# Transformer on eight cores: scores two units ahead, input norm in steps, expert and shared pieces reordered

## The edit

- Attention: the scores of unit i+2 are issued ahead of the values of unit i (before: i+1).
- Start: the constants load in two parts, x ahead of the weights; the norm of the input goes in steps among the value matmuls, which now follow the keys of each quarter; the zeros of the slots are written later.
- Projections: the residual's scale and row additions go from GpSimd to VectorE (scale and bias in one operation), and in the last stage to ScalarE; the spill of the residual takes it before the norm; the first blocks of the next stage are issued into the last steps of each projection.
- Experts: the shared weights are cast to bf16 into HBM once, ahead, and load from there through the SyncE queue, 1 MB to a piece; 8 A pieces and 4 B pieces of 256 columns for each half of the rows, one after every 2 blocks; two buffers of block rows, four of block outputs.

```diff
 ...
-    g["ws_g"] = t_("L1_ffn_Ws_gate")
-    g["ws_u"] = t_("L1_ffn_Ws_up")
-    g["ws_d"] = t_("L1_ffn_Ws_down")
+
+    sg = a_("L1_ffn_Ws_gate").reshape(8, 256, NC, 128).transpose(0, 3, 2, 1).reshape(8 * 128, 2048)
+    su = a_("L1_ffn_Ws_up").reshape(8, 256, NC, 128).transpose(0, 3, 2, 1).reshape(8 * 128, 2048)
+    g["ws_gu"] = np.ascontiguousarray(np.concatenate([sg, su], axis=1))
+    g["ws_d"] = np.ascontiguousarray(a_("L1_ffn_Ws_down").reshape(4, 256, 16, 128).transpose(0, 3, 2, 1).reshape(4 * 128, 4096))
 ...
+        self.wsgu = nc.dram_tensor("ws_gu_bf", [8 * 128, WS], BF16).ap()
+        self.wsd = nc.dram_tensor("ws_d_bf", [4 * 128, WS], BF16).ap()
 ...
-        XSL = place(80, "XSL", [128, 2 * D])
+        XSL = [place(80, "XSLa", [128, 2 * D]), place(44, "XSLb", [128, 2 * D])]
         XTS = place(84, "XTS", [128, NC * SB])
         HTS = place(88, "HTS", [128, 4 * SB])
         SG = place(90, "SG", [128, 2 * TQ])
-        YB = place(92, "YB", [128, 2 * TQ], F32)
+        YB = [place(92, "YBa", [128, TQ], F32), place(94, "YBb", [128, TQ], F32),
+              place(40, "YBc", [128, TQ], F32), place(42, "YBd", [128, TQ], F32)]
 ...
         def sp_pre(E):
             E.dma_start(out=tiles4(XRING[0][:, :]), in_=rows4(K.dx, 0)).then_inc(ld_x[0].sem, ld_x[0].tick("x", 16))
+            E.wait_ge(ld_x[0].sem, ld_x[0].at("x"))
             E.dma_start(out=tiles4(XRING[1][:, :]), in_=rows4(K.dx, 1)).then_inc(ld_x[1].sem, ld_x[1].tick("x", 16))
             for w in (2, 3):
                 E.wait_ge(ln_a.sem, ln_a.at("ln1", "nb", (w - 2) * 4 + 3))
                 E.dma_start(out=tiles4(XRING[w % 2][:, :]), in_=rows4(K.dx, w)).then_inc(ld_x[w].sem, ld_x[w].tick("x", 16))
+
+        def sp_zero(E):
             E.wait_ge(prep_v.sem, prep_v.at("zero"))
-            E.dma_start(out=K.xs.rearrange("(b p) d -> p b d", p=128),
-                        in_=ZERO[:, :].unsqueeze(1).to_broadcast([128, NB * SB // 128, D])).then_inc(xs_z.sem, xs_z.tick("z", 16))
+            for h in range(2):
+                E.dma_start(out=K.xs.rearrange("(b p) d -> p b d", p=128)[:, :, h * TQ:(h + 1) * TQ],
+                            in_=ZERO[:, :].unsqueeze(1).to_broadcast([128, NB * SB // 128, TQ])).then_inc(
+                    xs_z.sem, xs_z.tick("z", 16))
 ...
-        def dve_ln1(E, w):
-            E.wait_ge(ld_c.sem, ld_c.at("all"))
-            E.wait_ge(ld_x[w].sem, ld_x[w].at("x"))
-            for tt in range(w * 4, w * 4 + 6):
 ...
+        def dve_ln1(E, w, k):
+            tt = w * 4 + k
+            if k == 0:
+                E.wait_ge(ld_x[w].sem, ld_x[w].at("x"))
+            if k < 4:
+                dve_stats(E, "ln1", tt, x_in(tt))
+            if 0 < k < 5:
+                dve_shift(E, "ln1", tt - 1)
+            tt -= 2
+            if k >= 2 and tt % 2:
+                E.wait_ge(ln_t.sem, ln_t.at("ln1", tt))
+                for c in range(NC):
+                    E.tensor_scalar(XBC(c)[:, tt * 128:(tt + 1) * 128], ps_bf(7)[:, c * 128:(c + 1) * 128],
+                                    col("ln1_g", c), col("ln1_b", c), ALU.mult, ALU.add).then_inc(
+                        ln_2.sem, ln_2.tick(("ln1", tt)))
 ...
-        VG = [(h, tt) for h in range(2) for tt in range(16)]
-        VBANK = (0, 1, 2, 3, 6, 7)
+        VG = [(h, w * 4 + t) for w in range(NT) for h in range(2) for t in range(4)]
+        VBANK = (0, 1, 2, 3)
 ...
+        def pe_v(E, l, w):
+            if w == 0:
+                E.wait_ge(w_v.sem, w_v.at(l))
+            for j in range(w * 8, w * 8 + 8):
+                h, tt = VG[j]
+                b = VBANK[j % 4]
 ...
+                if l == 0 and w + 1 < NT and j % 8 < 6:
+                    pe_ln1(E, w + 1, j % 8)
 ...
+        def pool_cast_shared(E):
+            E.wait_ge(cv_d.sem, cv_d.n)
+            E.dma_start(out=K.wsgu[:, :], in_=dram["ws_gu"]).then_inc(cv_s.sem, cv_s.tick("s", 16))
+            E.dma_start(out=K.wsd[:, :], in_=dram["ws_d"]).then_inc(cv_s.sem, cv_s.tick("s", 16))
 ...
             scores(0)
+            scores(1)
             for i in range(len(UNITS)):
-                if i + 1 < len(UNITS):
-                    scores(i + 1)
+                if i + 2 < len(UNITS):
+                    scores(i + 2)
                 values(i)
 ...
+                if i in (NTT, NTT + 1):
+                    pe_block(E, 0, i - NTT)
 ...
-        def pool_proj0(E):
-            E.wait_ge(ld_p0.sem, ld_p0.at("r"))
-            for i in range(NTT + 3):
-                if i < NTT:
-                    E.wait_ge(ld_r[i // 4].sem, ld_r[i // 4].at(0))
-                    E.tensor_tensor(XR(i), XR(i), BBA[:, :], ALU.add).then_inc(pj_b.sem, pj_b.tick(i))
-                if i >= 3:
-                    pool_norm(E, "p0", i - 3, BBB[:, :])
+        def pool_add_rows(E):
+            E.wait_ge(ld_p0b.sem, ld_p0b.at("b"))
+            for i in range(NTT):
+                E.wait_ge(ld_r[i // 4].sem, ld_r[i // 4].at(0))
+                E.tensor_tensor(XR(i), XR(i), BBA[:, :], ALU.add).then_inc(pj_b.sem, pj_b.tick(i))
 ...
+        def dve_scaled(E, th, dh):
+            E.wait_ge(ld_b2.sem, ld_b2.at(th, dh))
+            for t in range(8):
+                tt = th * 8 + t
+                x = XR(tt)[:, dh * TQ:(dh + 1) * TQ]
+                E.wait_ge(ln_a.sem, ln_a.at("p0", "nb", tt))
+                E.scalar_tensor_tensor(x, x, lm("p0", tt, 2), B2H, ALU.mult, ALU.add).then_inc(
+                    f2_v.sem, f2_v.tick(("scaled", th, dh, t)))
+
         def dve_ffn2(E, th, dh, t):
             tt = th * 8 + t
             x = XR(tt)[:, dh * TQ:(dh + 1) * TQ]
             E.wait_ge(f2_pe.sem, f2_pe.at(th, dh, t))
-            E.wait_ge(ln_p.sem, ln_p.at("p0", "xr", tt))
+            E.wait_ge(f2_v.sem, f2_v.at("scaled", th, dh, t))
 ...
+        def sp_spill(E, w):
+            E.wait_ge(f2_v.sem, f2_v.at(w // 2, 1, (w % 2) * 4 + 3))
+            E.dma_start(out=rows4(K.xsp, w), in_=tiles4(XR4(w))).then_inc(sp_r[w].sem, sp_r[w].tick("s", 16))
 ...
+                if i in (NTT + 1, NTT + 2):
+                    pe_hidden_shared(E, ("A", 0, 0), i - NTT - 1, i - NTT)
 ...
+        def dve_scaled1(E, i):
+            E.wait_ge(ld_bp.sem, ld_bp.at("r"))
+            E.wait_ge(ld_r[i // 4].sem, ld_r[i // 4].at(1))
+            E.scalar_tensor_tensor(XR(i), XR(i), lm("f", i, 2), BPR[:, :], ALU.mult, ALU.add).then_inc(
+                pj_b.sem, pj_b.tick(("scaled", i)))
 ...
+        def act_rows1(E, tt):
+            E.activation(XR(tt), XR(tt), AF.Identity, scale=lm("p1", tt, 2), bias=lm("p1", tt, 3)).then_inc(
+                ln_a.sem, ln_a.tick(("p1", "xr", tt)))
 ...
-            out = [("A", 0, 0), ("A", 0, 1)]
-            for s in (("A", 0, 2), ("A", 0, 3), ("B", 0, 0), ("B", 0, 1), ("A", 1, 0), ("A", 1, 1), ("A", 1, 2), ("A", 1, 3)):
-                out += [("blk", j, 0) for j in itertools.islice(blocks, 4)] + [s]
-            return out + [("B", 1, 0), ("B", 1, 1)]
+            out = [("A", 0, q) for q in range(5)]
+            rest = [("A", 0, q) for q in range(5, 8)] + [("B", 0, q) for q in range(4)] + [("A", 1, q) for q in range(7)]
+            for s in rest:
+                out += [("blk", j, 0) for j in itertools.islice(blocks, 2)] + [s]
+            out += [("blk", j, 0) for j in blocks]
+            return out + [("A", 1, 7)] + [("B", 1, q) for q in range(4)]
 ...
+        def sp_shared(E, s):
             kind, th, q = s
-            dst, up = sw_place(s)
-            sem = w_shared(s)
-            if kind == "A":
-                E.dma_start(out=dst.rearrange("p (c n) -> p c n", c=NC),
-                            in_=dram["ws_g"].rearrange("(c p) n -> p c n", p=128)[:, :, q * TQ:(q + 1) * TQ]).then_inc(
-                    sem.sem, sem.tick(s, 16))
-                E.dma_start(out=up.rearrange("p (c n) -> p c n", c=NC),
-                            in_=dram["ws_u"].rearrange("(c p) n -> p c n", p=128)[:, :, q * TQ:(q + 1) * TQ]).then_inc(
-                    sem.sem, sem.tick(s, 16))
-            else:
-                E.dma_start(out=dst.rearrange("p (f n) -> p f n", f=16),
-                            in_=dram["ws_d"].rearrange("(f p) n -> p f n", p=128)[:, :, q * TQ:(q + 1) * TQ]).then_inc(
-                    sem.sem, sem.tick(s, 16))
+            k = SHARED.index(s)
+            if k == 0:
+                E.wait_ge(cv_s.sem, cv_s.at("s"))
+            elif k == 3:
+
+                E.wait_ge(pj_pe.sem, pj_pe.at(1, NTT - 1))
+            elif s in (("B", 1, 0), ("B", 1, 1)):
+                E.wait_ge(ex_d.sem, ex_d.at(NB - 1, 3))
+            elif s == ("B", 1, 2):
+                sh_end(E, ("A", 1, 7))
+            elif s == ("B", 1, 3):
+                sh_end(E, ("B", 1, 0))
+            elif k == 4:
+                sh_end(E, SHARED[0])
+            elif k > 4:
+                sh_end(E, SHARED[k - 1])
+            src = K.wsgu if kind == "A" else K.wsd
+            E.dma_start(out=sw_place(s)[:, :], in_=src[q * 128:(q + 1) * 128, :]).then_inc(
```

(152 more changed lines are left out.)

420 lines of the change are left out of this document (228 added, 192 removed).

## The program it belongs to

```python
x = L0_attn_x                                     # (8, 2048, 1024) f32, one row of 8 to a core
x = _layernorm(x + _L0_attn_ref(x, ...))          # attention, 16 heads of 64, causal
x = _layernorm(x + _L0_ffn_ref(x, ...))           # 1024 -> 4096 -> 1024
x = _layernorm(x + _L1_attn_ref(x, ...))          # attention with quantized k and v, LoRA
...  # and the mixture of experts below
# L0 attention:
h_in = layer_norm(x, ln1_g, ln1_b); q, k, v = split(h_in @ in_w.T)
k = (1.0 - s) * k + s * k_prev                    # smear along the sequence, per head
a = softmax(q @ k.T * D_HEAD ** (-0.5) + alibi + causal); o = a @ v
return layer_norm(o @ out_w.T, ln2_g, ln2_b)
# L0 FFN:
hidden = x @ W1 + b1
q = hidden + quantum_phase * w_imag * sin(theta + hidden * 0.1) * 0.1
return relu(q) @ W2 + b2
# L1 FFN: 16 experts, top 2, and a shared expert of 2048
gates = softmax(xt @ Wg.T); scores, inds = top_k(gates, 2); scores = scores / sum(scores)
h = silu(xt @ We_gate[e].T) * (xt @ We_up[e].T); y_e = h @ We_down[e].T   # 512 hidden
y = sum over the two chosen experts of scores * y_e
shared = silu(xt @ Ws_gate.T) * (xt @ Ws_up.T) @ Ws_down.T
y = y + sigmoid(xt @ Wsg.T) * shared
```

## The kernel as it stood

| | |
|---|---|
| measured time, median of 3 | 3179.26 us (3176.7 to 3278.36) |
| time of the profiled execution | 3162.23 us |
| its span, slowest core | 3160.7 us |
| PE busy | 2540.5 us (80%) |
| ACT / DVE / POOL busy | 1397.6 / 1292.3 / 512.1 us |
| PE waits for ACT XNB, 0 to 300 us | 82.6 us, 12 times |
| PE waits for DMA WS2L<-lb_p | 10.7 us, once |
| DMA, mean over the span | 115 GB/s; highest slices 244, 240, 239 GB/s |

### One profiled run, no edit

One profiled execution on the slowest core, in us unless ns is written; L12 is line 12 of the kernel. 1 busy time (PEld: TensorE's weight loads), 2 busy tenths in 40 slices (PEclk: granted clock), 3 DMA queues, 4 the chain that ended last, 5 costly groups with the idle time before them and its releaser, 6 DMA issues.

```text
span 3160.7 us, 42788 instructions; the slowest of 8 cores (3142.2 to 3160.7 us)
## 1 busy us (share of the span) xinstructions
PE 2540.5 (80%) x14596; PEld 1143.2 (36%) x14596; DVE 1292.3 (41%) x1864; ACT 1397.6 (44%) x2066; POOL 512.1 (16%) x324
## 2 busy tenths in 40 slices
PE   2798988886579999969987877695787778767885
PEld 1343332222234444423322222232454445444542
DVE  3536543225977077154664432252121112111237
ACT  4624677883367067065246778632111111111213
POOL 0000000004950000471000000056000000010131
PEclk9899999998889999989988999997998889888998
DMA  7988700004024554457873000204765756776687
GB/s 188 239 117 145 107 15 28 1 1 87 1 39 70 79 80 80 90 127 127 147 101 54 1 28 1 54 4 141 217 191 197 217 171 168 244 206 173 186 227 240
DMA packets 135359, 362.52 MB, mean 115 GB/s; under 512 B 10704, under 2 KB 68304, under 8 KB 125680
## 3 DMA queue, kind: packets, MB, share of 16 engines
q0 software_dynamic: 87968, 249.28, 39.0%
q1 hardware_dynamic: 45856, 109.24, 10.2%
q10 hardware_dynamic: 1328, 1.26, 0.1%
HBM read 411.89 MB, written 124.26 MB: 170 GB/s over the span
## 4 chain that ended last, share of the span: by engine, by line
PE 55%; DMA 13%; ACT 12%; DVE 9%; issue 6%; POOL 1%; another core or an unknown queue 1%; ACTq 1%; SPq 0%; DVEq 0%; POOLq 0%
PE ps L1251 7%; PE ps L1693 6%; DMA XSL<-x_by_slot 6%; PE ps L1267 6%; ACT PT L1021 5%; ACT PT L1016 5%; DMA y_by_slot<-YB 4%; PE ps L962 4%; PE ps L895 4%; PE ps L645 4%; PE ps L939 3%; PE ps L627 3%; PE ps L1839 3%; PE ps L969 2%; PE ps L1813 2%
## 5 line engine op out<-in xcount | busy, mean ns | idle before, releaser
L1016 ACT ACTIVATE PT<-ps,BIASC 128x512 bf16<-128x512 f32 (+3 forms) x640 | 355.6, 621 | 139.0 <-PE ps L949 67.0
L1021 ACT ACTIVATE PT<-ps,BIAP,KVC 128x1024 bf16<-128x1024 f32 (+1 forms) x320 | 332.2, 1073 | 124.0 <-PE ps L949 69.2
L962 PE MATMUL ps<-PT,ARV 128*64 128x512 bf16 (+3 forms) x1280 | 244.8, 371 | 155.2 <-ACT PT L1021 87.9
L1813 PE MATMUL ps<-XTS,WGU 128*128 128x256 bf16 x1984 | 240.8, 284 | 39.5 <-ACT SG L1707 31.8
L1707 ACT ACTIVATE SG<-ps 128x256 bf16<-128x256 f32 (+1 forms) x188 | 84.2, 456 | 404.5 <-PE ps L1813 187.4
L969 PE MATMUL ps<-PT,CONES 128*64 128x512 bf16 (+3 forms) x1280 | 240.3, 357 | 0.7
L939 PE MATMUL ps<-QW,ARK 64*128 64x512 bf16 (+3 forms) x1280 | 233.3, 361 | 2.6 <-DVE AUXR L1061 2.6
L1813 PEld LDWEIGHTS ps<-XTS,WGU 128*128 128x128 bf16 x1984 | 200.2, 102 | 81.6 <-issue 45.9
L1251 PE MATMUL ps<-XB,WBF 128*128 128x512 bf16 x1024 | 223.2, 381 | 1.2 <-DVE FR L1319 1.2
L1267 PE MATMUL ps<-WBF,HID 128*128 128x512 bf16 x1024 | 221.3, 379 | 0.0
L1113 DVE RECIPROCAL LC<-LC 128x512 f32<-128x512 f32 x64 | 214.6, 3353 | 6.6
(11 more groups left out here) (245 smaller groups left out, 3773.8 us busy)
## 6 DMA issues: line engine op xcount, KB each, us to landing
we_gu_bf<-we_gu POOLq DMA_DIRECT2D x16, 2048.0 KB, 19.1
WBF<-w_ff POOLq DMA_DIRECT2D x32, 1024.0 KB, 8.1
y_by_slot<-YB SPq DMA_DIRECT2D x124, 256.0 KB
we_d_bf<-we_d POOLq DMA_DIRECT2D x16, 1024.0 KB, 9.7
x_by_slot<-ZERO SPq DMA_DIRECT2D x1, 15872.0 KB, 56.2
XSL<-x_by_slot SPq DMA_DIRECT2D x31, 512.0 KB
WBKV<-w_qkv POOLq DMA_DIRECT2D x4, 2048.0 KB, 24.9
SW<-ws_g POOLq DMA_DIRECT2D x7, 1024.0 KB, 11.2
```

The costliest lines, as they stand in the source:

```text
L962: o = E.matmul(PS[4][hi * 64:hi * 64 + 64, f:TQ], ARV[:, kt * D + h * DH:kt * D + (h + 1) * DH], pt(i, hi)[:, f:TQ], start=kt == 0, stop=k ...
L1016: E.activation(pt(i, hi)[:, f:TQ], PS[b0 + hi][:, f:TQ], AF.Exp, scale=0.125, bias=BIASC[:, k:k + 1]).then_inc(at_e.sem, at_e.tick((l, i)))
L1021: E.activation(both(i)[:, :, f:TQ], PSALL[:, b0 * TQ:(b0 + 2) * TQ].rearrange("p (h q) -> p h q", h=2)[:, :, f:TQ], AF.Exp, scale=KVC[:, 4 ...
L1813: i = E.matmul(PS[b + k][:, 0:SB], WGU[:, o:o + 128], XTS[:, c * SB:(c + 1) * SB], start=c == 0, stop=c == NC - 1)
```

## Forecast, written ahead of the run

TensorE was taken as the limit, busy 2540.5 of 3160.7 us. Terms -85 -85 -40 -20 +8 +15, about -207 from 3179, gave 2972 us; 2990 was said because the clock may fall, range 2915 to 3080.

## Measured

Faster: a run takes 6.9% less time than it did.

The changed kernel takes 3010.03 us (median of 4, 2963.19 to 3102.43) against 3192.78 us for the kernel before in the same comparison. The ratio is 0.9314, 95% interval 0.9193 to 0.9434: 6.9% faster. The profiled execution took 2974.19 us; its slowest core is core 5, span 2972.5 us.

A forecast was written before the change was run, and what follows sets the result against it.

The forecast's parts named there:

- Attention: Attention stages: scores put ahead keep ScalarE's next unit ready, taking back 85 of 131.6 us of TensorE's waits for exponentials.
- Experts: Expert blocks: a second buffer for a block's rows loads them a block ahead, taking back 85 of 125.7 us of waits.
- 18 us in case the granted clock: Whole kernel: 2990 us said instead of the summed 2972, because the clock, 0.89 in the expert stage, may fall with more work.
- the single buffer of the down weights: Expert blocks: would start to show once the gaps are filled, so only 85 us, not all, is taken back.
- The 253 GB/s that filled gaps would ask for: Expert blocks, 2400 to 2800 us: 199 GB/s moved while TensorE works 315 of 400 us; filled gaps would need about 253.
- Start: First 300 us: norm steps among the values and zeros moved out of the crowded start take back 40 us.
- The longest of them: Start: TensorE's longest wait for an input norm's ScalarE step, 36.1 us, would mostly stay.
- Narrower shared output matmuls: Shared expert output in 256 columns: about 1024 x 121 ns against 512 x 226 ns, 8 us more.
- The 15 us for VectorE's new work: Residual's scale and add move from GpSimd to VectorE: about 15 us lost where VectorE then paces a row.
- The wait of 10.7 us for lb_p: TensorE's wait for lb_p, 10.7 us, goes; with the filled projection ends, counted as -20 us in the sum.

## Looking back

### Why the prediction was right, and where it wasn't

**The main cause.** The kernel got 6.9% faster because TensorE stopped waiting. The largest part is attention: issuing the scores of unit i+2 ahead of the values of unit i took 91 us out of its two stages. With the scores put back to one unit ahead, and nothing else changed, the two stages were 89 us longer (507 and 475 us against 466 and 428), the kernel took 3041 to 3052 us against 2963 to 2974, and TensorE waited 136 us for exponentials, against 61. Next come the experts with 75 us, the start with 30, and the first projection, the FFN and layer 1's norm, keys and values with some 21 (the second projection is in the experts' 75).

**The sum came out, in part by luck.** 2990 us was forecast, range 2915 to 3080; 3010.03 us was measured, and the kept runs are 2963 and 2974. The forecast sum was -207 us, the stages measured -217. Attention came out by its mechanism; the experts, the other large term, came out because gains and a loss that were not in the sum filled the place of one that did not come.

**Attention: right in mechanism and size.** Forecast -85 us from 131.6 us of waits, with TensorE setting the pace afterwards; measured -91. One reading in it was off: the 280 us of ScalarE's work in 480 came from a window that ended 196 us behind the attention. In the stage itself ScalarE worked 334 of 482 us and TensorE 373, so TensorE could still set the pace, by 40 us and not by 83.

**Experts: right size, wrong mechanism.** The forecast gave 85 us to a second buffer for the rows of a block, on the ground that TensorE waited 125.7 us for these rows and that they had one buffer. This step failed. TensorE still waits 129 us for them on the slowest core (108 us in the median of the cores, 68 before), and with the second buffer taken away the kernel took 2962 to 2975 us, the same time. The load of block j+1 stands in SyncE's program behind the four output writes of block j-1, and by then the single buffer was already free: the place of the load in the program set its start, and not the buffer. Moving the same load one block up in the program took 77 us more out (2884 to 2900 us), with no wait for the rows left. This could have been read from the trace before: the next rows' load goes out right behind SyncE's four output writes and 8 us after the buffer's last reader, as in this timeline of core 5:

```profile
...
2293.82 1.73 PE L1785 MATMUL ps<-CEYEB,XSL 128*128 128x128 bf16 x16 [3.69 <-DMA XSL<-x_by_slot]
...
2298.08 5.88 SPq L1862 DMA_DIRECT2D y_by_slot<-YB  x4
...
2304.04 0.46 SPq L1776 DMA_DIRECT2D XSL<-x_by_slot  x1
...
```

**What did speed up the experts.** The largest part that was measured is one that the forecast did not price: four buffers for the block outputs instead of two. Before, ScalarE stood 220 us (core 5) or 234 us (core 7) at an output buffer whose write to HBM had not landed, and its next SiLU came late, which held TensorE. With two buffers again the blocks took 738.0 us against 703.6, and ScalarE on core 7 waited 233 us again. TensorE's wait of 31.8 us for ScalarE's SiLU output (SG) stood in the trace before and was left out of the sum; on core 5 it was 67.4 us. Second, the shared weights: with those between the blocks cast on the way through GpSimd's queue again, the blocks took 728.4 us. These two are 34 and 25 us of the 93 us that the stage of the blocks gained; if they add, 34 us are left (finer pieces between the blocks, the clock) that no run takes apart. The stage around the routing, ahead of the blocks, gave 18 us back.

**The clock went the other way.** The forecast added 18 us in case the granted clock, 0.89 in the expert stage, fell with more work. It rose with fewer waits: on core 5, in the blocks, 0.88 before, 0.92 after the change, and 0.96 with the rows loaded earlier, and TensorE's busy time for the same stage went 622, 592 and 578 us (the last two with 256 matmuls more). The clock has two levels, 2.4 and 1.2 GHz (1.00 and 0.50 in these windows of core 5 after the change; length, busy of PE, PEld, DVE, ACT, POOL, clock, DMA, GB/s):

```profile
...
2295.10:2308.60 13.50, 9.95 (x77) 7.12 (x75) 3.08 (x6) 2.73 (x6) 1.89 (x2) 1.00 0.82 274
2308.80:2312.00 3.20, 2.73 (x19) 2.15 (x20) 0.69 (x1) 1.02 (x1) 0.00 (x0) 0.50 0.95 399
2312.20:2353.00 40.80, 36.42 (x302) 28.16 (x300) 10.72 (x21) 6.48 (x13) 3.77 (x4) 1.00 0.62 210
...
```

The lower level sets in at the end of TensorE's wait of 4.19 us for a block's rows (to 2309.27) and slows the block's turning and down matmuls: those of the down weights, 512 columns wide, last 379 ns in the median of this stage and up to 634 ns. On this core the clock fell 29 times in the stage before, 18 times after the change and 12 times with the rows loaded earlier, each time during or right behind a wait of TensorE. The Trainium skill, "TensorE: Matmul & The Clock Gate", section "What's actually happening", says that the gate follows how busy the array has been; the traces agree, and by that rule filled waits earn clock.

**Down weights.** The forecast had the single buffer of the down weights show once the rows came in time. In the changed kernel the rows don't, and the wait is 2.5 us; with the rows loaded earlier it is 51.4 us, with each gather starting 0.75 us after the buffer's last reader. The cause was right and waited behind another. The 253 GB/s that filled gaps would ask for, above any slice of the page before, were nearly reached: 247 GB/s over the whole stage.

**Start: 40 us forecast, 30 measured.** Of these, about 13 are the zeros: written at the start again, keys and values took 185.2 us against 169.1, and the first key matmul came 2.8 us earlier. On core 1 TensorE's waits for ScalarE's step of the input norm fell from 82.6 us to this:

```profile
...
PE ps L449 <- ACT XNB L442: 35.2, 9, 18.0
PE ps L631 <- DMA WBKV<-w_qkv: 15.8, 1, 15.8
...
```

The longest of them, which the forecast had mostly stay, fell from 36.1 to 18.0 us: VectorE's first statistics start at 12.7 us instead of 30.8, when they waited for the last small constant (SLP), whose load was issued at 5.2 us among those of x and the weights. Against it stands a new wait of 15.8 us for the key weights (WBKV), whose load now goes out at 13.2 us, behind the first rows of x, and not at 1.6. The norm in steps did not shorten keys and values beyond the zeros' part (170.2 before, 169.1 after): before, the norms of eight row tiles lay ahead of the first key matmul, and after the change those of four, so the work moved from one stage to the next.

**Costs and small terms.** Narrower shared output matmuls: 8 us forecast; 119.9 us after (71.7 + 33.4 + 14.8) against 118.1 before (88.5 + 29.6), so 2 us. The 15 us for VectorE's new work does not show: projection 0 with the FFN is 15 us shorter and layer 1's norm, keys and values 6 us. The wait of 10.7 us for lb_p went, as forecast, but one for the gate's weights (WG) stands near its place, 9.8 us on core 1 and 12.9 on core 5. Projection 1 with the first shared pieces is 33 us longer, 14.5 of them the moved piece. The other 18 show best on the half of the chip that is early there (core 5 before, core 1 after): TensorE's busy time grew by 16 us, and new are waits of 7.3 us for the first shared weights, 6.0 for VectorE's columns of XB and 3.6 for VectorE's routing step (RTB). What set them off no run shows.

**Open.** In projection 1 with the first shared pieces cores 4 to 7 took 221 to 232 us and cores 0 to 3 202 to 208; in the kernel before, and in the runs with the weights cast on the way and with the zeros at the start, cores 0 to 3 were the late ones. The late half holds a wait for a SiLU and one for nothing that the profile shows, 16.7 and 12.1 us on core 1 before, 19.7 and 13.0 on core 5 after. Which half is late moves the slowest core by some 25 us, and no run here tells why.

### What to carry to other kernels

A wait for a load says that the load landed late, not that its buffer was missing. Look up when the load was issued and what stood ahead of it in the program of the engine that issues it: a second buffer helps only if the issue also moves up. And an engine off the critical path (ScalarE, 44% busy) can still hold the critical one, when its work in program order stands behind a wait for a write.

### What the runs showed that was not expected

- A wait is worth less than it measures: with two output buffers TensorE waited 93 us more for ScalarE's results (median of the cores), but 69 us less for the rows, and the stage grew by only 34 us.
- 16 MB of zeros written in the first 200 us cost 16 us there and nothing measurable in the middle of attention (465.7 us without them, 465.6 with them), though the DMA engines were then busy 81% of attention 0 on core 1.
- With one load moved up in a program, and so fewer waits, the granted clock of the blocks rose from 0.93 to 0.96 in the median of the cores, and TensorE's busy time fell by 14 us on core 5.
